# A one-core kernel of a recurrent attention layer and a routed feed-forward layer: setup, weight preparation, step slots and the order of the SyncE queue rearranged

## The chip, the cores and the metric

One core of a Trainium2 chip runs the whole kernel. The time is that of one execution in microseconds (us); several executions were timed, and one more was recorded by the hardware profiler. Engines are called PE (TensorE, matmul), ACT (ScalarE), DVE (VectorE), POOL (GpSimd) and SP (SyncE, here only a queue of DMA issues).

## The reference

Both layers work on x of 8 x 1024 tokens of 128 channels. "Layernorm" has neither scale nor shift.

```
# attention part, on layernorm(x); 16 heads of width 8, decay w per head
r, k, v = shifted mixes of x times Wr, Wk, Wv ;  g = gelu(mix times Wg)
per chunk of Q steps:  y = (r k * Wmat) v + (r state) * decay ;  state = decay * state + (k * decay) v
yn = groupnorm(y) * ln_w + ln_b ;  x1 = x + layernorm(yn * g @ Wo)
# feed-forward part, on h = layernorm(x1)
shared = gelu(h @ Wfc_s + bfc_s) @ Wproj_s + bproj_s
gate   = top 2 of 8 of softmax(h @ Wr), renormalised
routed = sum over experts e of gate_e * (gelu(h @ Wfc[e] + bfc[e]) @ Wproj[e] + bproj[e])
out = x1 + layernorm(shared + routed)
```

## The kernel before

The 8192 tokens are 16 tiles of 512. A tile goes through the attention part (projections `a_prj` and `a_g` on PE, evictions `a_ev` on ACT, `a_kr` and eight outer products `a_kv` on POOL into buffers `kv`, eight Toeplitz matmuls `a_toep` on PE, eight `a_prod` on DVE), then the group norm and output product, then the router (`b_xl` on DVE writes `xhl`; `b_xT` on SP transposes it by DMA into `xTt`; `b_lg`, `route`, `place`). POOL scatters the rows of `xhl` to `rows` in memory by expert (`scatter`). The last tile of each of six groups (tiles 1, 4, 8, 12, 14, 15) also runs `blocks`, twelve small DVE instructions that write the table `tbl` of the group's 128-row blocks.

The feed-forward part is cut into 60 units of 512 rows: 16 shared units (one for each tile, on `xTt`) and 44 routed units of four blocks each. `x_load` on SP loads a routed unit's four blocks by DMA transposes from `rows` into `xX`; `fc` and `proj` run on PE, `gelu` and `evict` on ACT; `y_store` on SP writes the result (`yw`) back. At the end POOL gathers two rows for each token (`gather`), DVE combines them, and ACT, POOL and DVE do the last norm (`f_sq`, `f_rs`, `f_out`), and SP stores (`f_store`).

Order. Every engine's program is one loop over the same 361 slots (`for z in SLOTS`). A step of tile t stands at slot 16 t + its constant (`Z_...`); a unit with number m has `fc` in slots 4 m to 4 m + 3, `proj` in 4 m + 4 to 4 m + 7, `evict` in 4 m + 8 and `y_store` in 4 m + 9. The slots only fix the order on each engine; the engines meet by semaphores alone, and each executes in order. What one engine has in one slot follows the order in which the loop's body names it. On SP that was:

```
t: a_xT(t)      LOAD_AT: x_load(k), four transposes      STORE_AT: y_store(n)      u: b_xT(u)
```

The loads of unit k are in slot 4 m' + 1, m' being the number of the routed unit two before. `b_xT` (slot 41 + 16 u) feeds the shared unit and `b_lg` of tile u, both at slot 44 + 16 u. One wait of PE matters below: `a_toep(t, 1)`, at slot 16 t + 16, first waits with `past(pe, "t_n", NT * sum(u <= t - 2 for u in LAST))` until `blocks` of tile t - 2 is through, since both use bank `bkT1`.

The weights of the nine experts (the shared one first) are prepared in slots 4 to 55, one each 6 slots: SP loads (`w_load`), POOL subtracts a row (`w_sub`), SP loads the bias into the row that this freed (`w_bias`), ACT makes the high halves (`w_fc_hi`), POOL the low halves (`w_low`), ACT centres the second weight (`w_proj`). Ahead of the loop stand the constants, the decay matrices `toep` and the mixed weights `wm`.

## Time and profile before

| what | value |
|---|---|
| timed runs, median of 3 | 944.12 us (938.81 to 944.46) |
| the profiled execution | 937.3 us, of it 935.6 us from first to last instruction |
| PE busy / DVE / POOL / ACT | 80% / 62% / 57% / 46% of the span |
| granted clock of PE, mean | 0.929 of full speed |
| chain that ended last, by engine | PE 32%, SP's queue 23%, DVE 19%, issue 10%, DMA 7% |

"Busy" is the time in which an engine executes; the chain is followed back from the last instruction through what released each step. The clock has two levels, 2.4 GHz (1.0) and 1.2 GHz (0.5). The profiled execution is 0.7% shorter than the median of the timed runs.

### The profile page before, as it was taken

The page shows a single profiled execution, that of the slowest core. Times are in us where ns is not written, and L with a number is a line of the kernel's source. Part 1 is how long each engine was busy: PE and PEld are TensorE (multiplying, and loading weights), DVE is VectorE, ACT ScalarE, POOL GpSimd, SP SyncE. Part 2 cuts the span into 40 slices and gives each one's busy share as a digit, 9 for nine tenths or more (in the row PEclk, how much of TensorE's full clock was granted, in tenths as well). Part 3 has the DMA queues.
Part 4 walks back from the last instruction along what each step waited for, and adds up shares of the span by engine and source line. Part 5 has one row for each costly group of instructions (what it writes and reads, how often), then busy time and mean ns, then how long its engine had stood idle before and what let it go on. Part 6 is the DMA issues. An engine that isn't in the chain of part 4 may idle for free.

```text
span 935.6 us, 20950 instructions
## 1 busy us (share of the span) xinstructions
PE 752.2 (80%) x6172; PEld 611.1 (65%) x6172; DVE 576.1 (62%) x1782; ACT 432.8 (46%) x1063; POOL 532.0 (57%) x594
## 2 busy tenths in 40 slices
PE   1366676879899998989899898889997979998830
PEld 1144353658778795868778696868785868887720
DVE  3487796987768686868869376948783330102221
ACT  3546655345554544545555355345542434344310
POOL 4257455555564566675465737684655455356553
PEclk9989797889999998999999899999998989999975
DMA  6643534244461346354243615251335343445531
GB/s 185 178 132 117 125 134 147 68 127 138 135 193 42 114 136 192 97 142 119 86 115 91 161 40 138 61 158 47 102 98 149 89 125 104 106 101 136 149 109 42
DMA packets 175550, 110.57 MB, mean 118 GB/s; under 512 B 96707, under 2 KB 149067, under 8 KB 175446
## 3 DMA queue, kind: packets, MB, share of 16 engines
q1 hardware_dynamic: 167254, 92.44, 34.4%
q0 software_dynamic: 8192, 16.79, 6.6%
q8 instruction: 59, 0.97, 0.5%
q14 instruction: 45, 0.37, 0.1%
HBM read 24.22 MB, written 65.01 MB: 95 GB/s over the span
## 4 chain that ended last, share of the span: by engine, by line
PE 32%; SPq 23%; DVE 19%; issue 10%; DMA 7%; POOL 6%; ACT 3%; POOLq 0%; DVEq 0%; ACTq 0%
PE bank L1222 31%; SPq L426 12%; DMA xTt<-xhl 4%; SPq L440 3%; DVE prod L902 3%; POOL yg L614 3%; DVE y L912 3%; SPq L405 2%; SPq L433 2%; SPq L396 2%; POOL rows L597 2%; SPq L389 1%; DMA yg<-in_L_ffn_bfc 1%; DVE y L911 1%; DVE xres L956 1%
## 5 line engine op out<-in xcount | busy, mean ns | idle before, releaser
L1222 PE MATMUL bank<-wexp,hid 128*128 (+1 forms) x1920 | 266.1, 283 | 5.0 <-ACT yw L741 4.4
L1222 PEld LDWEIGHTS bank<-wexp,hid 128*128 128x128 f32 x1920 | 246.5, 195 | 16.3 <-issue 7.7
L735 ACT ACTIVATE hid<-bank 128x512 f32<-128x512 f32 x240 | 141.0, 594 | 191.2 <-PE bank L1222 178.6
L1222 PE MATMUL bank<-kv,toep 128*128 128x256 f32 x512 | 143.5, 407 | 29.9 <-DVE prod L902 15.7
L1222 PE MATMUL bank<-xX,wexp 128*128 128x128 f16 x2112 | 152.4, 220 | 3.6 <-ACT hid L735 1.6
L597 POOL DMA_INDIRECT rows<-xhl,slots x128 | 127.9, 999 | 43.9 <-issue 36.7
L614 POOL DMA_INDIRECT yg<-rows,slots x128 | 125.1, 978 | 46.0 <-issue 36.7
L573 POOL TENSOR_TENSOR kv<-rkv 128x512 f32<-128x512 f32 x128 | 135.3, 1072 | 12.2 <-PE bank L1222 12.0
L1222 PEld LDWEIGHTS bank<-xX,wexp 128*128 x2112 | 126.5, 98 | 16.2 <-issue 5.5
L1222 PEld LDWEIGHTS bank<-kv,toep 128*128 128x128 f32 x512 | 93.0, 200 | 47.4 <-issue 28.7
L1222 PE MATMUL bank<-xTt,wexp 128*128 128x512 f16 x192 | 60.0, 427 | 45.6 <-DMA xTt<-xhl 34.1
L902 DVE TENSOR_TENSOR prod<-bank,rkv 128x512 f32<-128x512 f32 x128 | 87.0, 680 | 8.8 <-PE bank L1222 7.7
L911 DVE TENSOR_REDUCE y<-prod 128x32 f32<-128x256 f32 x128 | 79.1, 618 | 5.8 <-DVE prod L902 0.5
L912 DVE TENSOR_REDUCE y<-prod 128x32 f32<-128x256 f32 x128 | 77.7, 607 | 0.0
L1093 DVE SCALAR_TENSOR_TENSOR acc<-yg,gk,acc 128x128 f32<-128x128 f32 x128 | 35.0, 347 | 64.0 <-DMA acc<-shared 36.2
L1222 PE MATMUL bank<-wa_lo,xta 128*128 128x384 f16 x128 | 45.2, 353 | 31.3 <-DMA xta<-xha 21.8
L1222 PE MATMUL bank<-wa_hi,xta 128*128 128x384 f16 x256 | 67.9, 350 | 0.0
L1101 DVE SCALAR_TENSOR_TENSOR ob<-acc,frs,xres 128x128 f32<-128x128 f32 x64 | 23.7, 433 | 61.4 <-POOL frs L535 61.4
L658 ACT ACTIVATE rkv<-bank 128x384 f32<-128x384 f32 x64 | 30.8, 489 | 55.4 <-PE bank L1222 55.2
L741 ACT ACTIVATE yw<-bank 128x512 f32<-128x512 f32 x60 | 35.8, 597 | 42.8 <-PE bank L1222 36.4
L1222 PEld LDWEIGHTS bank<-xTt,wexp 128*128 128x128 f16 x192 | 15.1, 102 | 60.8 <-issue 35.3
L533 POOL TENSOR_SCALAR ave<-amv 128x4 f32<-128x4 f32 x16 | 3.1, 192 | 90.5 <-DVE amv L861 90.3
(184 smaller groups left out, 1074.9 us busy)
## 6 DMA issues: line engine op xcount, KB each, us to landing
rows<-zeros SPq DMA_DIRECT2D x140, 256.0 KB, 2.6
rows<-yw SPq DMA_DIRECT2D x176, 64.0 KB
shared<-yw SPq DMA_DIRECT2D x64, 64.0 KB
acc<-shared SPq DMA_DIRECT2D x16, 256.0 KB
out<-ob SPq DMA_DIRECT2D x16, 256.0 KB, 2.4
xres<-in_L_attn_x SPq DMA_DIRECT2D x7, 512.0 KB, 7.3
xX<-rows SPq DMA_TRANSPOSE x176
yg<-in_L_ffn_Wfc SPq DMA_DIRECT2D x8, 256.0 KB, 2.7
```

The costliest lines, as they stand in the source:

```text
L426: sp.dma_start_transpose(dst[:, b], rows_of[g][bass.ds(v, P), :].bitcast(F16))\
L573: pool.tensor_tensor(kv[n % 3][:, :].rearrange("p (f n m) -> p f n m", n=N, m=N), k.unsqueeze(3).to_broadcast([P, 2 * Q, N, N]), v.unsquee ...
L597: pool.indirect_dma_start(out=rows_of[g].bitcast(F16), out_offset=bass.IndirectOffsetOnAxis(ap=slots[:, 2 * Q * u + i:2 * Q * u + i + 1], ...
L614: pool.indirect_dma_start(out=yg[u % 2][:, P * i:P * (i + 1)], out_offset=None, in_=rows_of[g], in_offset=bass.IndirectOffsetOnAxis(ap=slo ...
L658: return act.activation(o, i, ACT.Copy, scale=scale)
L735: act.activation(hid[:, n % 2, j, :], bkF[j % 2][:, :], ACT.Gelu_apprx_tanh, scale=FC_DESCALE)\
L741: act.activation(yw[n % 2][:, :], bkP[:, :], ACT.Copy, scale=PROJ_DESCALE).then_inc(s["y_ev"], 1)
L902: dve.tensor_tensor(prod[n % 2][:, :].rearrange("p (f n m) -> p f n m", n=N, m=N), bkT[n % 2][:, :].rearrange("p (f n m) -> p f n m", n=N, ...
L911: dve.tensor_reduce(y4[:, 2 * p], p5[:, 0], AX.X, ALU.add)
L912: dve.tensor_reduce(y4[:, 2 * p + 1], p5[:, 1], AX.X, ALU.add).then_inc(s["a_red"], 1)
L1093: dve.scalar_tensor_tensor(out=a, in0=yg[u % 2][:, (Q * k + q) * P:(Q * k + q + 1) * P], scalar=gk[:, 2 * Q * u + Q * k + q:2 * Q * u + Q ...
L1222: return pe.matmul(o, lhsT, rhs, start=start, stop=stop, **k)
```

## The change

- **Setup.** ACT evicts the transposed weights ahead of the decay exponentials, and the exponentials are split around the first tile's normalisation; the first tile's statistics, `a_rstd(0)` and `nmr(0)` come first; the preparation of biases, Wo and router weights stands behind the first tile's steps; `wrt` is subtracted in slot 5. PE's waits ahead of the first projection are for `wa_low` and `setup_ev` alone. Seven loads of x that stood ahead of SP's loop are spread over slots 12, 44, ... 204.
- **Expert weights.** One each 8 slots from slot 10 to 78; the bias row is loaded together with the other 127 rows, so that `w_bias` and its wait are gone; `w_proj` comes ahead of `w_fc_hi`.
- **Steps.** Statistics of the next tile move from slot 0 to -7, its `a_rstd` from 1 to -4 (now ahead of `a_kr`); `kv` has five buffers, and the products are issued up to two a slot; `b_xl` moves to 41, `blocks` from 47 to 49, the scatter from 54 to 52. The output stores of tiles 7 to 14 come 5 to 16 slots earlier, and so do most of their gathers.
- **SP's queue.** `b_xT` is ahead of `x_load` in its slot; `x_load` issues one block a slot; a shared unit is stored by one DMA in place of four.

```diff
-Z_STATS, Z_RSTD, Z_NMR, Z_XN, Z_XL, Z_XT, Z_EDGE, Z_PRJ, Z_G = 0, 1, 2, 3, 4, 5, 7, 8, 12
-Z_KR, Z_RT, Z_KVM, Z_ST, Z_INT, Z_KV, Z_TOEP, Z_RS, Z_Y = 13, 14, 15, 16, 17, 14, 15, 16, 24
+Z_STATS, Z_RSTD, Z_NMR, Z_XN, Z_XL, Z_XT, Z_EDGE, Z_PRJ, Z_G = -7, -4, 0, 1, 3, 4, 6, 8, 12
+Z_KR, Z_RT, Z_KVM, Z_ST, Z_INT, Z_TOEP, Z_RS, Z_Y = 13, 14, 15, 16, 17, 15, 16, 24
+Z_KV = (14, 14, 15, 15, 16, 17, 18, 19)
 Z_SQ, Z_GN, Z_YN, Z_YNT, Z_ZT, Z_ZZ, Z_O, Z_OSQ, Z_ORS, Z_X1 = 25, 26, 28, 29, 30, 31, 32, 33, 34, 35
-Z_XST, Z_XRS, Z_XN2, Z_XL2, Z_XT2, Z_LG, Z_ROUTE, Z_RANK, Z_PLACE = 36, 37, 38, 40, 41, 44, 45, 46, 47
-Z_SCAT = 54
-PREP0, PREP_STEP = 4, 6
+Z_XST, Z_XRS, Z_XN2, Z_XL2, Z_XT2, Z_LG, Z_ROUTE, Z_RANK, Z_PLACE = 36, 37, 38, 41, 41, 44, 45, 46, 47
+Z_BLOCKS, Z_SCAT = 49, 52
+PREP0, PREP_STEP = 10, 8
 
...
-    z = 16 * LAST[g] + Z_SCAT + 5
-    put(LOAD_AT, max(z, 4 * UNIT_M[X_NO[k - 2]] + 1) if k >= 2 else z, k)
+    z = 16 * LAST[g] + Z_SCAT + 6
+    loaded = max(z, 4 * UNIT_M[X_NO[k - 2]] + 1, loaded + BLK) if k >= 2 else z + BLK * k
+    for b in range(BLK):
+        put(LOAD_AT, loaded + b, (k, b))
...
+        KB = 5
+        kv = [sb(f"kv{i}", [P, TOK]) for i in range(KB)]
...
+                sp.dma_start(w_fc[i % 2][P - 1:P, :], bfc[e:e + 1, :] if e < E else bfc_s.rearrange("(a c) -> a c", a=1))\
+                  .then_inc(s[f"w_in{i % 2}"], 16)
...
-            def w_bias(i):
-                e = E if i == 0 else i - 1
-                sp.wait_ge(s["w_sub"], i + 1)
-                sp.dma_start(w_fc[i % 2][P - 1:P, :], bfc[e:e + 1, :] if e < E else bfc_s.rearrange("(a c) -> a c", a=1))\
-                  .then_inc(s[f"w_row{i % 2}"], 16)
...
-            def x_load(k):
+            blocks_at = {}
+
+            def x_load(k, b):
                 n = X_NO[k]
                 g, i = UNITS[n][1:]
-                if i == 0:
-                    sp.wait_ge(s["t_n"], NT * (g + 1))
-                    past_tiles(sp, "disp", LAST[g] + 1, 16 * 2 * Q)
-                if k >= XB:
-                    sp.wait_ge(s["b_fc"], J * (X_NO[k - XB] + 1))
+                if b == 0:
+                    if i == 0:
+                        sp.wait_ge(s["t_n"], NT * (g + 1))
+                        past_tiles(sp, "disp", LAST[g] + 1, 16 * 2 * Q)
+                    if k >= XB:
+                        sp.wait_ge(s["b_fc"], J * (X_NO[k - XB] + 1))
+                    blocks_at[k] = row_regs(g, i, 0)
                 dst = xX[k % XB][:, :].rearrange("p (k h t) -> p k h t", k=BLK, h=2)
-                for b, v in enumerate(row_regs(g, i, 0)):
-                    sp.dma_start_transpose(dst[:, b], rows_of[g][bass.ds(v, P), :].bitcast(F16))\
-                      .then_inc(s[f"u_in{k % XB}"], 16)
+                sp.dma_start_transpose(dst[:, b], rows_of[g][bass.ds(blocks_at[k][b], P), :].bitcast(F16))\
+                  .then_inc(s[f"u_in{k % XB}"], 16)
...
-                    for b in range(BLK):
-                        sp.dma_start(shared_of[UNITS[n][1]][:, qs(b)], yw[n % 2][:, qs(b)])\
-                          .then_inc(s[f"y_st{n % 2}"], 16)
+                    sp.dma_start(shared_of[UNITS[n][1]], yw[n % 2][:, :]).then_inc(s[f"y_st{n % 2}"], 16)
...
-            w_load(0)
-            w_load(1)
-            for b in range(1, B):
-                sp.dma_start(xd[:, b, :, :], xv[:, b, :, :]).then_inc(s[f"x_in{b + 1}"], 16)
             for z in SLOTS:
+                for b in range(1, B):
+                    if z == 32 * b - 20:
+                        sp.dma_start(xd[:, b, :, :], xv[:, b, :, :]).then_inc(s[f"x_in{b + 1}"], 16)
                 t = tile_at(z, Z_XT)
                 if t is not None:
                     a_xT(t)
-                for k in LOAD_AT.get(z, ()):
-                    x_load(k)
+                u = tile_at(z, Z_XT2)
+                if u is not None:
+                    b_xT(u)
+                for k, b in LOAD_AT.get(z, ()):
+                    x_load(k, b)
                 for n in STORE_AT.get(z, ()):
                     y_store(n)
-                u = tile_at(z, Z_XT2)
-                if u is not None:
-                    b_xT(u)
-                for i in range(EXP):
-                    if z == PREP0 + PREP_STEP * i + 1:
-                        w_bias(i)
-                    if z == PREP0 + PREP_STEP * i + 5 and i + 2 < EXP:
+                if z == Z_XT:
+                    w_load(1)
+                for i in range(EXP - 2):
+                    if z == PREP0 + PREP_STEP * i + 6:
                         w_load(i + 2)
...
-            pool.wait_ge(s["rest_in"], 16 * 2)
-            pool.tensor_tensor(wrt[:, :], wrt[:, :], wrtb[:, :], ALU.subtract).then_inc(s["r_sub"], 1)
...
                 for p in range(HP):
-                    t = tile_at(z, Z_KV + p)
+                    t = tile_at(z, Z_KV[p])
                     if t is not None:
                         a_kv(t, p)
                 for i in range(EXP):
...
+                if z in (2, 3):
+
+                    half = slice((z - 2) * HP, (z - 1) * HP)
+                    pool.wait_ge(s["toep_e"], half.stop)
...
+                if z == 5:
+                    pool.wait_ge(s["rest_in"], 16 * 2)
+                    pool.tensor_tensor(wrt[:, :], wrt[:, :], wrtb[:, :], ALU.subtract).then_inc(s["r_sub"], 1)
...
+            act.wait_ge(s["setup_t"], 1)
+            copy(pcol[:, :], bkP[:, 0:NB]).then_inc(s["setup_ev"], 1)
+            for i in (V_, R_, K_, G_):
+                act.wait_ge(s["setup_t"], 5)
+                copy(wst[:, i, :], (bkA, bkB, bkC, bkT0)[i][:, 0:C]).then_inc(s["setup_ev"], 1)
...
                 if z == Z_XN:
+                    decays(range(HP // 2))
                     act.wait_ge(s["wmix"], 2)
                     copy(wa_hi[:, :, :, :], wm, W_SCALE).then_inc(s["wa_ev"], 1)
+                    decays(range(HP // 2, H))
+                    act.wait_ge(s["setup_t"], 6)
+                    copy(wo_t[:, :], bkT1[:, 0:C]).then_inc(s["setup_ev"], 1)
+                if z == Z_G + 1:
                     act.wait_ge(s["br_n"], 3)
                     copy(b_view, bprow.rearrange("p (e c) -> p e c", c=C), W_SCALE).then_inc(s["br_hi"], 1)
+                    act.wait_ge(s["r_sub"], 1)
+                    copy(wrt_hi[:, :], wrt[:, :], W_SCALE).then_inc(s["late_ev"], 1)
...
                 for i in range(EXP):
                     if z == PREP0 + PREP_STEP * i + 1:
+                        w_proj(i)
+                    if z == PREP0 + PREP_STEP * i + 3:
                         w_fc_hi(i)
-                    if z == PREP0 + PREP_STEP * i + 3:
...
+            nmr(anm, amv, ars, "a_rs", "a_nmr", 0)
             dve.wait_ge(s["setup_ev"], 5)
 
...
             for z in SLOTS:
+                u = tile_at(z, Z_XL2)
+                if u is not None:
+                    b_xl(u)
...
                 u = tile_at(z, Z_PLACE)
                 if u is not None:
                     place(u)
-                    if u in LAST:
-                        blocks(LAST.index(u))
+                u = tile_at(z, Z_BLOCKS)
+                if u in LAST:
+                    blocks(LAST.index(u))
...
-            pe.wait_ge(s["setup_ev"], 6)
             for z in SLOTS:
...
                     t = tile_at(z, Z_PRJ + q)
                     a_int(t)
                 if z == Z_TOEP:
                     pe.wait_ge(s["toep_d"], H)
+                    pe.wait_ge(s["setup_ev"], 6)
+                    pe.wait_ge(s["set_a"], 4)
                 for p in range(HP):
                     t = tile_at(z, Z_TOEP + p)
                     if t is not None:
...
                     b_ynT(u)
+                if z == Z_O:
+                    pe.wait_ge(s["late_lo"], 3)
                 u = tile_at(z, Z_O)
                 if u is not None:
...
```

The order of PE's instructions is the same in both kernels. Three places where the order changes; first the setup, on two engines.

DVE, setup, from the end of `a_stats(0)`; `hid` holds the mixed weights here, `xX` the bias rows, `anm` is what the first normalisation on ACT waits for. Before:

```order
L861 BN_AGGR amv<-ast 128x2 [waits a_st] x4
L1116 TENSOR_REDUCE hid<-hid 128x16 [waits setup_ev]
L1118 SCALAR_TENSOR_TENSOR hid<-hid 128x128 [waits set_d]
L1123 TENSOR_TENSOR hid<-hid,pcol 128x512 [waits setup_ev,set_d]
L1126 TENSOR_TENSOR hid<-hid 128x512 [waits wmix]
L1130 TENSOR_REDUCE hid<-xX 64x9 [waits br_in]
L1132 SCALAR_TENSOR_TENSOR xX<-hid,xX 64x1152 [waits br_n]
L1136 TENSOR_TENSOR xX<-xX 64x1024 [waits br_n]
L1139 TENSOR_REDUCE om<-wo_t 128x1 [waits setup_ev]
L1141 SCALAR_TENSOR_TENSOR wo_t<-om,wo_t 128x128 [waits set_d]
L1144 SCALAR_TENSOR_TENSOR wrt_lo<-wrt,wrt_hi 128x8 [waits late_ev]
L865 SCALAR_TENSOR_TENSOR anm<-amv,ars 128x4 [waits a_rs]
```

After:

```order
L869 BN_AGGR amv<-ast 128x2 [waits a_st] x4
L1124 TENSOR_REDUCE hid<-hid 128x16 [waits setup_ev]
L1126 SCALAR_TENSOR_TENSOR hid<-hid 128x128 [waits set_d]
L873 SCALAR_TENSOR_TENSOR anm<-amv,ars 128x4 [waits a_rs,set_d]
L1132 TENSOR_TENSOR hid<-hid,pcol 128x512 [waits setup_ev]
L1135 TENSOR_TENSOR hid<-hid 128x512 [waits wmix]
L879 SCALAR_TENSOR_TENSOR xha<-xn,xha 128x512 [waits a_xh]
L1155 SCALAR_TENSOR_TENSOR wa_lo<-hid,wa_hi 128x1024 [waits wa_ev]
L1159 SCALAR_TENSOR_TENSOR toep<-ident,lwb,toep 128x128 [waits toep_m] x16
L1163 TENSOR_REDUCE hid<-xX 64x9 [waits br_in]
L1165 SCALAR_TENSOR_TENSOR xX<-hid,xX 64x1152 [waits br_n]
```

The norm's `anm` moves ahead of the mixed weights, and the work on biases, Wo and the diagonals of `toep` behind the low halves `wa_lo`; `wrt_lo` is not in this stretch any more.

POOL, setup, from the masking of `toep` (`yg` and `wexp` are expert weights, `kend` and `rpow` the decayed keys and rows of tile 0). Before:

```order
L650 AFFINE_SELECT toep<-toep 128x2048 [waits toep_e]
L543 TENSOR_TENSOR yg<-yg,acc 128x512 [waits w_in0]
L548 TENSOR_TENSOR wexp<-yg,wexp 128x512 [waits w_hi,w_sc]
L543 TENSOR_TENSOR yg<-yg,acc 128x512 [waits w_in1]
L548 TENSOR_TENSOR wexp<-yg,wexp 128x512 [waits w_hi,w_sc]
L559 TENSOR_TENSOR kend<-rkv,wend 128x16x4x8 [waits a_ev]
L559 TENSOR_TENSOR rpow<-rkv,wpow 128x16x4x8
L573 TENSOR_TENSOR kv<-rkv 128x512 [waits a_ev]
L573 TENSOR_TENSOR kv<-rkv 128x512 x2
L543 TENSOR_TENSOR yg<-yg,acc 128x512 [waits w_in0]
L533 TENSOR_SCALAR ave<-amv 128x4 [waits a_mv,a_xn]
```

After:

```order
L651 AFFINE_SELECT toep<-toep 128x1024 [waits toep_e] x2
L656 TENSOR_TENSOR wrt<-wrt,wrtb 128x8 [waits rest_in]
L541 TENSOR_TENSOR yg<-yg,acc 127x512 [waits w_in0]
L531 TENSOR_SCALAR ave<-amv 128x4 [waits a_mv,a_xn]
L533 TENSOR_TENSOR ars<-ave,neghalf 128x4 [waits a_ve]
L558 TENSOR_TENSOR kend<-rkv,wend 128x16x4x8 [waits a_ev]
L558 TENSOR_TENSOR rpow<-rkv,wpow 128x16x4x8
L572 TENSOR_TENSOR kv<-rkv 128x512 [waits a_ev]
L572 TENSOR_TENSOR kv<-rkv 128x512
L547 TENSOR_TENSOR wexp<-yg,wexp 128x512 [waits w_hi,w_sc]
L572 TENSOR_TENSOR kv<-rkv 128x512 x3
```

The second expert's two steps have left; the second tile's `ave` and `ars` now stand ahead of tile 0's `kend`, and wait for `a_mv`.

DVE where tile 4 closes its group. Before (from the last instruction of `blocks`; `kvm`, `state` and `prod` are tile 6's attention steps):

```order
L1080 SCALAR_TENSOR_TENSOR tbl<-exf,rof 1x8x4 [waits t_n]
L877 TENSOR_TENSOR kvm<-bank,heads 128x512 [waits a_int,a_KV_ps]
L951 TENSOR_TENSOR zz<-zT,gT 128x512 [waits b_o,b_zT]
L856 BN_STATS ast<-xres 128x6 [waits a_mv,x_in4]
L856 BN_STATS ast<-xres 128x6 x3
L861 BN_AGGR amv<-ast 128x2 [waits a_st,a_nmr,a_ve]
L861 BN_AGGR amv<-ast 128x2 [waits a_st] x3
L892 SCALAR_TENSOR_TENSOR state<-kvm,wl 128x128 [waits a_stt,a_kvm]
L892 SCALAR_TENSOR_TENSOR state<-state,wl,kvm 128x128 [waits a_stt] x2
L902 TENSOR_TENSOR prod<-bank,rkv 128x512 [waits a_red,a_toep]
```

After (from the last instruction of `place`):

```order
L1039 CAST slots<-slf 128x8 [waits r_n]
L885 TENSOR_TENSOR kvm<-bank,heads 128x512 [waits a_int,a_KV_ps]
L959 TENSOR_TENSOR zz<-zT,gT 128x512 [waits b_o,b_zT]
L873 SCALAR_TENSOR_TENSOR anm<-amv,ars 128x4 [waits a_rs]
L900 SCALAR_TENSOR_TENSOR state<-kvm,wl 128x128 [waits a_stt,a_kvm]
L900 SCALAR_TENSOR_TENSOR state<-state,wl,kvm 128x128 [waits a_stt] x2
L910 TENSOR_TENSOR prod<-bank,rkv 128x512 [waits a_red,a_toep]
L919 TENSOR_REDUCE y<-prod 128x4x8 [waits a_prod,b_ynT]
L920 TENSOR_REDUCE y<-prod 128x4x8
L1063 TENSOR_SCALAR cnt_i<-bank 1x8 [waits b_cnt]
```

`blocks` (its first instruction writes `cnt_i`) now stands behind `kvm`, `zz`, `state` and the first product of tile 6.

SP around `b_xT` of tile 6 (L413; L426 and L429 are loads of blocks, L440 and L441 row stores). Before:

```order
L396 TENSOR_LOAD tbl
L397 ISA
L440 ISA [waits y_ev]
L440 DMA rows<-yw 128x128
L440 ISA
L440 DMA rows<-yw 128x128
L440 ISA
L440 DMA rows<-yw 128x128
L440 ISA
L440 DMA rows<-yw 128x128
L413 DMA_TRANSPOSE xTt<-xhl 128x8x128 [waits b_lg,b_fc,b_xl]
```

After:

```order
L447 DMA acc<-shared 128x512 [waits w_sub,y_st0]
L429 ISA
L429 DMA_TRANSPOSE xX<-rows 128x2x128
L389 DMA rows<-zeros 128x512
L429 ISA
L429 DMA_TRANSPOSE xX<-rows 128x2x128
L413 DMA_TRANSPOSE xTt<-xhl 128x8x128 [waits b_lg,b_fc,b_xl]
L429 ISA
L429 DMA_TRANSPOSE xX<-rows 128x2x128
L396 TENSOR_LOAD tbl
L397 ISA
L441 ISA [waits y_ev]
```

The transpose `xTt` stood behind the unit's four loads (further up) and its four stores; now single loads stand about it, and the stores behind it.

## Rows read from the trace of the kernel before

**Rows 1.** All waits; columns: engine, line, what ended them; us in total, times, longest.

```profile
PE bank L1222 <- DMA xTt<-xhl: 34.1, 12, 6.1
...
PE bank L1222 <- DMA xta<-xha: 21.8, 1, 21.8
...
PE bank L1222 <- DVE tbl L1080: 9.0, 4, 2.7
...
PE bank L1222 <- ACT rkv L658: 5.0, 2, 4.0
...
PE bank L1222 <- ACT yw L741: 4.4, 6, 1.9
```

**Rows 2.** Timeline, 0 to 65 us; columns: start, length, engine, line, instruction, idle before.

```profile
9.03 0.35 DVE L861 BATCH_NORM_AGGREGATE amv<-ast 128x2 f32<-128x6 f32 x4
...
11.77 4.76 ACT L785 ACTIVATE toep<-hid,lwb 128x128 f32<-128x128 f32 x16
...
17.42 1.33 DVE L1118 SCALAR_TENSOR_TENSOR hid<-hid 128x128 f32<-128x128 f32 x1
...
25.26 0.29 DVE L1141 SCALAR_TENSOR_TENSOR wo_t<-om,wo_t 128x128 f32<-128x128 f32 x1
...
25.74 1.65 ACT L664 ACTIVATE xn<-xres,anm,ars 128x128 f32<-128x128 f32 x4 [8.25 <-DVE anm L865]
...
31.66 4.29 DVE L1167 SCALAR_TENSOR_TENSOR toep<-ident,lwb,toep 128x128 f32<-128x128 f32 x16
...
32.65 0.48 PE L1222 MATMUL bank<-wa_lo,xta 128*128 128x384 f16 x1 [21.79 <-DMA xta<-xha]
...
45.14 1.05 POOL L559 TENSOR_TENSOR kend<-rkv,wend 128x512 f32<-128x512 f32 x1
...
51.99 0.68 DVE L902 TENSOR_TENSOR prod<-bank,rkv 128x512 f32<-128x512 f32 x1
...
64.98 0.33 PE L1222 MATMUL bank<-wa_lo,xta 128*128 128x384 f16 x1
```

**Rows 3.** Timeline, tile 10's transpose.

```profile
516.44 0.68 DVE L973 SCALAR_TENSOR_TENSOR xhl<-xn,xhl 128x512 f16<-128x512 f32 x1
...
521.41 5.71 SPq L426 DMA_TRANSPOSE xX<-rows  x4
...
529.82 1.25 SPq L413 DMA_TRANSPOSE xTt<-xhl  x1
...
533.06 1.44 PE L1222 MATMUL bank<-xTt,wexp 128*128 128x512 f16 x3 [4.31 <-DMA xTt<-xhl]
```

**Rows 4.** Two tile periods; each engine's busy us (instructions), granted clock, DMA share, GB/s.

```profile
308.85:347.50 38.65, 37.44 (x323) 31.49 (x323) 29.82 (x94) 21.10 (x44) 22.27 (x24) 1.00 0.42 114
347.50:391.42 43.92, 40.20 (x322) 32.11 (x322) 31.36 (x94) 21.20 (x45) 29.92 (x33) 0.92 0.45 130
```

**Rows 5.** Timeline, where the routing group of tiles 2 to 4 is closed.

```profile
283.31 0.15 DVE L1055 TENSOR_SCALAR cnt_i<-bank 1x8 int32<-1x8 f32 x1 [0.65 <-PE bank L1222]
...
286.04 0.67 DVE L877 TENSOR_TENSOR kvm<-bank,heads 128x512 f32<-128x512 f32 x1
...
286.26 1.85 PE L1222 MATMUL bank<-kv,toep 128*128 128x256 f32 x4 [2.32 <-DVE tbl L1080]
...
288.65 0.74 DVE L892 SCALAR_TENSOR_TENSOR state<-state,wl,kvm 128x128 f32<-128x128 f32 x2
...
289.31 0.68 DVE L902 TENSOR_TENSOR prod<-bank,rkv 128x512 f32<-128x512 f32 x1
...
290.44 0.62 DVE L911 TENSOR_REDUCE y<-prod 128x32 f32<-128x256 f32 x1 [0.46 <-DVE prod L902]
```

**Rows 6.** Timeline, the tail.

```profile
906.81 1.88 SPq L440 DMA_DIRECT2D rows<-yw  x4
...
907.96 0.31 ACT L748 ACTIVATE ob<-acc 128x128 f32<-128x128 f32 x1 [8.92 <-DVE acc L1093]
...
910.16 1.05 POOL L614 DMA_INDIRECT yg<-rows,slots  x1 [5.59 <-DMA rows<-yw]
```

133 lines of the change are left out of this document (62 added, 71 removed).

## The prediction

> **What bounds the kernel now.** I read the list of waits first, then the timeline at the few places where PE waits, then the windows of single tiles. PE is busy in 80% of the span, and from 200 us to 870 us it is the engine that all others wait for, so a microsecond taken off its waits there is one off the span. The list [rows 1] says which waits are worth something: 34.1 us on the transpose `xTt`, in 12 pieces; 21.8 us in one piece on the first tile's `xta`, the whole setup; 9.0 us on `tbl`, four pieces, one for each group that is closed while the attention part still runs; 5.0 us on evictions and 4.4 us on unit evictions. POOL's long waits for ACT at the weight preparation are on an engine with slack, and count only where a product of keys and values is queued behind them. Before 180 us the attention chain and DVE bound the tiles; there PE's share says little.
>
> **The change part by part.** All sums go against the profiled execution, 937.3 us (0.7% under the median of 944.1).
>
> *Setup, up to the first projection.* DVE has the statistics at 9.38 us, but ACT normalises only at 25.74, having waited for `anm`, which stands on DVE behind mixed weights, biases and Wo [rows 2]. After the change `anm` waits only for POOL's reciprocal root and DVE's two centring steps, both through by about 11.8; ACT reaches `xn` at 11.9, behind `wend`, which in the trace ends just ahead of the exponentials' start at 11.77 (the same work is ahead of it, the exponentials are not). From `xn` to PE's first projection the trace has 32.65 - 25.74 = 6.9 us, so the projection comes at 18.8: **13.8 us earlier**. The low halves that PE now also waits for must be there: 14.2 (norm done) + 4 of 16 exponentials at 0.3 + 1.0 + 1.2 = 17.7, in time. The seven loads of x that leave SP's prologue cost nothing either way; at slots 12, 44, ... SP is idle or has fills, and each is 13 slots ahead of its reader.
>
> *From there to tile 1's first projection.* Before: 64.98 - 32.65 = 32.3 us [rows 2]. Three things stood in the way, ACT's weight preparation among the evictions, POOL's ahead of `kend` (at 45.14), and the statistics ahead of the state. Now POOL's `ave`, `ars` of tile 1 stand ahead of `kend` and wait for DVE, whose queue holds the sixteen diagonals (4.29 us, the second half not before the last exponentials, 11.9 + 2.3 + 1.0 + 4.76 = 20.0, and their masking, 1.0; so to 23.2), bias work (3.9), Wo (0.6) and statistics (1.2): 28.9, and `kend` at 30.2. `kend`, `rpow`, the first product of keys and values and its Toeplitz matmul take 1.05 each, and the state is ready at about the same time: first `prod` at 34.4, where the trace has 51.99. From `prod` to the next tile's projection I keep the trace's 64.98 - 51.99 = 13.0, and add 1.0 for `w_low(0)`, which stands between the second and third product and waits for ACT. That gives 48.4 in place of 64.98: **-16.6 us** with the part above. Bounds: 13.8 if the second part gives nothing, 22 if POOL is not held.
>
> *Slots 24 to 80.* The freed weight row takes the wait for `w_bias` out of ACT's and POOL's queues, two more `kv` buffers and the earlier statistics take POOL's stops out. Of PE's waits there I count the 4.0 of [rows 1]'s 5.0 us on evictions and 2 us of waits on products: **-6**. Between 0 and -12. The weights end at slot 78, two slots ahead of the first routed unit at 80; a wait of up to 2 us there is within that.
>
> *The tile's transpose.* At tile 10 [rows 3], `xhl` is ready at 517.12, SP issues the transpose at 529.82, behind four loads of blocks that take 5.7 us, a shared unit's stores, a routed unit's stores and fills, and PE takes it at 533.06 after 4.31 us of waiting. From `xhl` to the use it needs 0.7 + 1.25 + 2: with the transpose at the head of its slot it is there at 520.4, 8 us before PE asks at 528.7. The same sum for the other tiles with a wait leaves 5 to 8 us of slack everywhere but at tiles 0 and 2, where SP issued at once (3.7 and 2.4 of the 34.1 stay). So 34.1 - 6.1 = 28 us go. Then the clock: the period with the 3.0 us wait of tile 6 has 40.20 us of PE for 322 matmuls at a mean grant of 0.92, the one before it 37.44 for 323 at 1.00 [rows 4]. That is 2.8 us for one stretch at the lower level (1.2 GHz) behind a wait; there are four such stretches and a short one, of which I take 9 us. **-37**; what is late next is the arrival of PE itself. `b_xl` in slot 41 stands behind `a_y`, under 1 us, out of the slack.
>
> *`blocks` two slots later.* This is the term that speaks against the change. PE's `a_toep(t, 1)` waits for `blocks` of tile t - 2. In the trace `blocks` starts at 283.31 and PE is let go at 286.26, after 2.3 us; `kvm`, state and first product follow [rows 5]. In the new order they come first: from `place`'s end (283.31 less the 0.65 for which DVE stood idle for the count), `kvm` and `zz` 1.3, `anm` 0.1, state 1.1, first `prod` and its reductions 2.3, then `blocks` 2.8 = 290.3. PE waits 6.3 us in place of 2.3: **+4.0** each for tiles 6 and 10, about +2 for tile 14, where DVE had longer to stand idle for the count, and +4 for tile 3, before 180 us. Waits of 4 to 6 us had a stretch at the lower clock behind them, 2.3 us each: +7. Together **+17** after 200 us and **+4** before. Bounds: 0, if DVE is far enough ahead; +30 if the product waits in turn.
>
> *SP's other work.* Single loads hide in slots where SP is idle; a shared unit's store saves three issues of 0.5 us on SP. In the tail the store of a unit is behind one load and not four, which takes some 2 of the 4.4 us of `yw` waits. The earlier gathers do not start earlier, since tile 13's wait for their group's last store, but the last unit's store is now also behind tile 14's output store. That one follows the squares at 907.96 [rows 6] by 1.1 + 1.2 + 1.1 and so issues at about 911.5, where the last store stood at 906.81: 5 later, less 2 for POOL's queue, which is then free of `f_rs`. **+3 - 2 = +1**, bounds -3 and +6.
>
> Sum: -16.6 - 6 + 4 - 37 + 17 + 1 = -37.6, so 937.3 - 37.6 = 899.7 profiled. A timed median stood 0.7% above its profile; I take half of that and forecast **903 us**.
>
> **The rivals.**
> - *The later `blocks` is free* (DVE has the first product done by the time of PE's count). Without the 21 us: 882. For it: DVE stands idle at the count at all four places. Against: `state` and `prod` depend on PE's own results of that slot.
> - *The transpose's gain turns into another wait.* DVE is 30 us busy in a tile of 39; if router, norm and product steps are late next, PE waits for them. With a third of the 37 left: 903 + 25 = 928. Against: 5 to 8 us of slack at each.
> - *Slower: single loads come late.* A unit's last block is now issued 3 slots later, with 4 slots to its matmuls in place of 7. A unit's loads take SP 5.7 us [rows 3] and its stores some 2 more, nearly what PE takes for a routed unit. If SP's queue lags PE by more than 5 us, each of the 44 units waits; 2 us each is 88 us, less the 38: 990. It decides from the point at which output stores, which now come closer together, block SP. Against: the queue has idle time after each unit in the trace.
> - *It does not do what it says.* SP may reach slot 41 late, held by a store's wait for ACT or an output store's for DVE, so that `xTt` is issued as late as before, while the waits on `tbl` grow; and the last expert's `w_low` (slot 78) may hold PE at slot 80 for what the setup has won. 937.3 + 21 less a rest of 20: within 1% of 944. Against: SP was free at tiles 0 and 2 when `xhl` was done.
> - *A shared port.* DVE's centring step took 1.33 us while POOL masked `toep`, the same form 0.29 at 25.26 [rows 2]. Products packed into six slots hit `kvm` and state; two of them, 1 us each, in the four tiles that DVE bounds, is 8 us: 911. The Trainium skill (SBUF — State Buffer, "SBUF: two separate sides") tells it as an exclusive lock of the pair of ports that DVE and GpSimd share.
>
> **How the numbers follow.** Forecast 0.50 (890 to 916), `blocks` free 0.19, gain turned into waits 0.13, shared port 0.07, no change 0.06, slower 0.05. To hold 8 in 10 the range reaches over the free `blocks` and a part of the third case: 878 to 926. Faster by over 1% is all but the last two and a little: 0.89; same 0.06; slower 0.05. A measurement of this kernel tells about 1% from no change.
>
> **What would show it.** The first projection at 19 us and the second tile's at 48; SP's `xTt` transpose within 0.1 us of `xhl`'s end and no PE wait on it after 200 us; four waits of PE on `tbl`, 4 to 6 us each, with the lower clock behind them; the last gather some 3 us later against PE's end than before. It is wrong if PE waits for `xX` (loads late), if the `tbl` waits stay at 2 us, or if PE waits for DVE's products after 200 us.

## The result and the profile after

The changed kernel takes **950.15 us** (median of 6 runs, 947.26 to 951.73) beside 941.8 us for the kernel before on the same chips. The ratio is **1.0118, 95% interval 1.0078 to 1.0157**: slower by 1.2%, where the forecast was 903 us and faster. The profiled execution took 951.16 us, its span 949.4.

Where the time went is plain once each tile's first projection is read off in both traces. The changed kernel starts 9.4 us ahead (23.21 against 32.65 us) and is still 6.7 ahead at tile 3 (134.58 against 141.29). At tile 4 it is 6.1 behind (189.24 against 183.11), at tile 15 it is 23.7 behind (688.81 against 665.07), and from there to the end it wins back 9.9 (260.59 against 270.53 us).

The list of waits of PE after, its main entries (columns as in [rows 1]; line 1233 is line 1222 of before):

```profile
PE bank L1233 <- DVE tbl L1088: 25.2, 4, 8.7
PE bank L1233 <- DMA xTt<-xhl: 24.2, 3, 12.1
PE bank L1233 <- ACT hid L739: 23.7, 15, 6.1
PE bank L1233 <- DMA xta<-xha: 18.6, 2, 12.3
PE bank L1233 <- DVE prod L910: 12.6, 11, 3.2
PE bank L1233 <- DVE slots L1039: 8.6, 5, 2.4
...
PE bank L1233 <- POOL kend L558: 7.3, 4, 2.4
PE bank L1233 <- DVE pos L1028: 5.2, 2, 3.0
PE bank L1233 <- DVE asg L1009: 4.9, 2, 4.1
PE bank L1233 <- ACT rkv L662: 4.0, 2, 2.0
```

Against [rows 1], the transposes' twelve waits have become three. Two of these are longer than any before, and both fall while experts' weights are being loaded. The waits on `tbl` have nearly tripled, and `slots`, `pos` and `asg`, the router's steps on DVE, are nearly new (18.7 us, 2.2 before). Experiments 4 to 6 tie the last two kinds to steps that moved, experiments 1 to 3 the first to an edit that the forecast had taken for a small gain. The waits on `hid`, ACT's results in the feed-forward part (13.2 us before), come up in experiment 7.

**The weight load.** SP's queue while the weights of one expert are loaded, of the kernel after and then of the kernel before (start, length of the issue, line, transfer):

```profile
89.27 0.26 SPq L369 DMA_DIRECT2D yg<-in_L_ffn_Wfc  x1
89.58 3.58 SPq L370 DMA_DIRECT2D acc<-in_L_ffn_Wfc  x1
93.20 0.64 SPq L372 DMA_DIRECT2D yg<-in_L_ffn_bfc  x1
93.89 0.38 SPq L375 DMA_DIRECT2D yg<-in_L_ffn_Wproj  x1
95.45 4.82 SPq L413 DMA_TRANSPOSE xTt<-xhl  x1
```

```profile
98.47 0.37 SPq L372 DMA_DIRECT2D yg<-in_L_ffn_Wfc  x1
98.88 0.46 SPq L374 DMA_DIRECT2D acc<-in_L_ffn_Wfc  x1
99.38 0.43 SPq L377 DMA_DIRECT2D yg<-in_L_ffn_Wproj  x1
...
104.08 1.23 SPq L413 DMA_TRANSPOSE xTt<-xhl  x1
```

The instruction right behind the first load holds SP for 3.58 us; its twin of before took 0.46. It is the same transfer in both; what differs is the load ahead of it, of 127 rows in place of 128. The transpose that follows takes 4.82 us to issue in place of 1.23. All nine such instructions take 3.3 to 4.5 us. The rows above hold the transpose of tile 0. At tile 1 the same pattern gives PE its longest wait on a transpose (issued at 143.91, landed 8.9 us later):

```profile
152.90 1.01 PE L1233 MATMUL bank<-xTt,wexp 128*128 128x512 f16 x2 [12.12 <-DMA xTt<-xhl]
```

**The group close.** What answers to [rows 5] is the group of the same tiles, on DVE and then on PE:

```profile
288.06 0.69 DVE L885 TENSOR_TENSOR kvm<-bank,heads 128x512 f32<-128x512 f32 x1
...
291.01 0.68 DVE L910 TENSOR_TENSOR prod<-bank,rkv 128x512 f32<-128x512 f32 x1
...
292.84 0.14 DVE L1063 TENSOR_SCALAR cnt_i<-bank 1x8 int32<-1x8 f32 x1
...
295.45 0.18 DVE L1088 SCALAR_TENSOR_TENSOR tbl<-exf,rof 1x32 int32<-1x32 f32 x1
```

```profile
295.78 2.04 PE L1233 MATMUL bank<-kv,toep 128*128 128x256 f32 x4 [6.32 <-DVE tbl L1088]
```

The order is the one that the change asks for (`kvm` and the first product, then `cnt_i` to `tbl`), and PE waits 6.3 us, the figure of the forecast. The windows of the undisturbed period before it and of this one, in the columns of [rows 4], show the clock behind such a wait:

```profile
232.16:271.26 39.10, 37.72 (x325) 31.42 (x324) 31.81 (x94) 21.11 (x44) 22.93 (x25) 1.00 0.57 143
271.26:319.61 48.35, 40.79 (x324) 34.08 (x323) 34.32 (x106) 21.43 (x45) 22.54 (x25) 0.89 0.41 117
```

One matmul fewer takes PE 3.1 us more, at a mean grant of 0.89 in place of 1.00: PE stands idle and then runs a stretch at the lower level (the four Toeplitz matmuls right behind the wait take 2.04 us, later groups of four 1.08).

**The router's steps.** In the period of tile 8, DVE and then POOL (it is the router of tile 6 that runs there):

```profile
370.67 6.77 DVE L998 TENSOR_TENSOR dl<-top 128x4 f32<-128x4 f32 x1
377.37 0.17 DVE L1000 CAST tif<-tix 128x32 f32<-128x32 uint32 x1
```

```profile
370.25 1.05 POOL L558 TENSOR_TENSOR kend<-rkv,wend 128x512 f32<-128x512 f32 x1
371.25 1.05 POOL L558 TENSOR_TENSOR rpow<-rkv,wpow 128x512 f32<-128x512 f32 x1
372.26 5.16 POOL L572 TENSOR_TENSOR kv<-rkv 128x512 f32<-128x512 f32 x5
381.60 1.20 POOL L572 TENSOR_TENSOR kv<-rkv 128x512 f32<-128x512 f32 x1 [4.18 <-PE bank L1233]
```

`dl` is a difference of four numbers a partition. It takes 0.14 us in half of the tiles, and here 6.77. It ends at 377.44, and POOL's unbroken run of seven instructions ends at 377.42. PE then takes `asg` after a wait of 4.12 us. The longest `dl` of before is 2.95 us.

The other long cases end in the same way. `prp`, a later product of the router, takes 4.47 us in one tile, and the end of POOL's run is at 427.48 where `prp` ends at 427.57:

```profile
423.10 4.47 DVE L1034 TENSOR_TENSOR prp<-oh,pos 128x64 f32<-128x64 f32 x1
```

```profile
421.30 6.18 POOL L572 TENSOR_TENSOR kv<-rkv 128x512 f32<-128x512 f32 x6
```

The `dl` at 555.01 and the `prp` at 605.59 (4.41 and 3.79 us) end 0.03 and 0.08 us behind such a run, and so does the long `dl` of before (364.46 to 367.40, POOL's run to 367.38, three products in it and not five or six).

### The profile page after: what moved, and what is told of

Same layout as the page of the kernel before. It is cut to its first block, busy times and chain, and to the rows that moved or that the text cites. A ratio compares the mean times of both kernels' runs of the same rounds, so it can differ in the third digit from the quotient of the medians.

```text
span 949.4 us, 20904 instructions
## 1 busy us (share of the span) xinstructions
PE 757.2 (80%) x6172; PEld 616.8 (65%) x6172; DVE 617.6 (65%) x1782; ACT 431.7 (45%) x1063; POOL 534.2 (56%) x595
## 4 chain that ended last, share of the span: by engine, by line
PE 49%; DVE 19%; SPq 11%; issue 8%; POOL 5%; DMA 4%; ACT 3%; POOLq 0%; DVEq 0%; ACTq 0%
PE bank L1233 48%; SPq L429 4%; POOL yg L613 4%; DMA xTt<-xhl 2%; DVE ob L1109 2%; SPq L441 2%; DVE dl L998 2%; DVE prod L910 1%; DVE prp L1034 1%; DVE y L920 1%; SPq L370 1%; DVE zz L959 1%; DMA xta<-xha 1%; DVE oh L1004 1%; DVE tix L995 1%
## 5 line engine op out<-in xcount | busy, mean ns | idle before, releaser
L1233 PE MATMUL bank<-kv,toep 128*128 128x256 f32 x512 | 148.8, 419 | 47.7 <-DVE tbl L1088 25.2
L1233 PE MATMUL bank<-xX,wexp 128*128 128x128 f16 x2112 | 155.6, 223 | 15.7 <-ACT hid L739 11.2
L1233 PEld LDWEIGHTS bank<-xX,wexp 128*128 x2112 | 129.0, 99 | 29.5 <-issue 18.7
L1233 PEld LDWEIGHTS bank<-kv,toep 128*128 128x128 f32 x512 | 95.7, 206 | 66.6 <-issue 41.9
L1233 PE MATMUL bank<-xTt,wexp 128*128 128x512 f16 x192 | 56.4, 405 | 36.7 <-DMA xTt<-xhl 24.2
L1109 DVE SCALAR_TENSOR_TENSOR ob<-acc,frs,xres 128x128 f32<-128x128 f32 x64 | 28.6, 508 | 62.3 <-POOL frs L533 62.3
L531 POOL TENSOR_SCALAR ove<-oss 128x4 f32<-128x4 f32 x16 | 3.1, 194 | 107.2 <-ACT zT L716 107.2
L745 ACT ACTIVATE yw<-bank 128x512 f32<-128x512 f32 x60 | 35.8, 597 | 50.4 <-PE bank L1233 49.7
```

The costliest lines, as they stand in the source:

```text
L745: act.activation(yw[n % 2][:, :], bkP[:, :], ACT.Copy, scale=PROJ_DESCALE).then_inc(s["y_ev"], 1)
L1109: dve.scalar_tensor_tensor(out=ob[u % 2][:, qs(q)], in0=acc[u % 2][:, qs(q)], scalar=frs[:, q:q + 1], in1=chunk_of(xres, u, q), op0=ALU.mu ...
L1233: return pe.matmul(o, lhsT, rhs, start=start, stop=stop, **k)
```

## The experiments

Ratios are to the kernel before, run beside it on the same chip, with 95% intervals; 0.001 is 0.94 us. The changed kernel stands at 1.0118. By the intervals a difference of two such ratios is good to some 4 to 7 us. Lines of an edit that only fit a semaphore count to the number of loads are left out of the diffs below (`...`).

**1. `split_load`: the 127 rows in two loads.**

```diff
-                sp.dma_start(w_fc[i % 2][0:P - 1, :], src[0:P - 1, :]).then_inc(s[f"w_in{i % 2}"], 16)
+                for r in ((0, 112), (112, P - 1)):
+                    sp.dma_start(w_fc[i % 2][r[0]:r[1], :], src[r[0]:r[1], :]).then_inc(s[f"w_in{i % 2}"], 16)
...
```

> The changed kernel, but each expert's first weight load of 127 rows is written as two loads, of 112 rows and of 15. Theory A (the 127-row load is what costs the time before 190 us: in the changed kernel SP stands 3.3 to 4.5 us in the load issued behind it, where the kernel before has 0.43 us, and the transposes issued next take 4.4 to 4.8 us to issue and 8.9 us to land): the instruction behind falls back to about 0.4 us, the first projection comes at 20 and not at 23.2 us, PE's waits on xTt fall from 24.2 us in 3 to about 8, tile 4's first projection comes at about 172 instead of 189.2, and the time falls from 950 to 935 to 940. Rival B (the transposes are late because fills and loads of any shape crowd the queues there): issue and waits stay, time within 3 us of 950. Rival C (the time moves to the next wait before 190 us, on DVE's products or on tbl): waits on xTt go, tile 4's projection still comes after 183.

Measured: 0.9936 (0.9915 to 0.9957), 17 us off the changed kernel. Theory A, near on every point: waits on `xTt` 10.2 us (8 expected), tile 4's projection at 171.45 (172), the first projection at 18.61 (20). SP's queue at the same expert as above:

```profile
86.21 0.83 SPq L370 DMA_DIRECT2D yg<-in_L_ffn_Wfc  x2
87.09 0.38 SPq L371 DMA_DIRECT2D acc<-in_L_ffn_Wfc  x1
87.52 0.28 SPq L373 DMA_DIRECT2D yg<-in_L_ffn_bfc  x1
87.84 0.39 SPq L376 DMA_DIRECT2D yg<-in_L_ffn_Wproj  x1
92.40 1.96 SPq L414 DMA_TRANSPOSE xTt<-xhl  x1
```

**2. `before_127`: the kernel before with such a load.**

```diff
-                sp.dma_start(w_fc[i % 2], wfc[e] if e < E else wfc_s).then_inc(s[f"w_in{i % 2}"], 16)
                 src = wfc[e] if e < E else wfc_s
+                sp.dma_start(w_fc[i % 2][0:P - 1, :], src[0:P - 1, :]).then_inc(s[f"w_in{i % 2}"], 16)
+                sp.dma_start(w_fc[i % 2][P - 1:P, :], src[P - 1:P, :]).then_inc(s[f"w_in{i % 2}"], 16)
...
```

> The kernel before with one edit: each expert's first weight load, of 128 rows, is written as one of 127 rows and one of a single row; the bias row comes later as before. Theory A (a load of 127 rows is what holds SP and what queues behind it): SP's instruction behind these two takes 3 us and more where it has 0.43, and the kernel is slower, ratio 1.005 to 1.02, by waits on xta and xTt before 180 us. Rival B (the single row, the bias, which the changed kernel loads right behind, is what stalls SP): no instruction over 1 us, ratio within 0.3% of 1. Rival C (SP stalls but nothing waits for it in this order): instruction at 3 us, ratio within 0.3% of 1.

Measured: 1.0716 (1.066 to 1.0773), slower by 68 us, far more than theory A's 0.5 to 2%. The instruction behind the 127 rows stands still here too, though it is now a load of one row (for seven of the nine experts it takes 3.2 to 3.9 us, once 8.15, and once the stall falls on the instruction after it):

```profile
94.97 0.39 SPq L373 DMA_DIRECT2D yg<-in_L_ffn_Wfc  x1
95.40 3.43 SPq L374 DMA_DIRECT2D yg<-in_L_ffn_Wfc  x1
98.87 0.36 SPq L375 DMA_DIRECT2D acc<-in_L_ffn_Wfc  x1
```

The first projection comes at 48.20 us, and PE's waits grow on `kv` (19.3 us in all), `kend` (17.5), `rkv` (13.4) and `zT` (12.1): in this order ACT and POOL wait for the weights amid the tile's steps. The trace bears that out: ACT's waits for the bias rows are 85.9 us in 8 where the kernel before has 27.4 in 7 (the longest 16.3 for 8.0), and POOL's for ACT at the same weights 116.3 for 49.7. That a load of 127 rows stalls SP is shown from both sides. That these waits are why the price is four times as high here is a reading of the trace; no run tests it.

**3. `shapes`: which numbers of rows do it** (read from the trace of a single execution). The base is the kernel `three` of experiment 9, which has the two loads of experiment 1; the lines are those that differ from them.

```diff
-                for r in ((0, 112), (112, P - 1)):
+                cut = (112, 112, 126, 120, 96, 64, 111, 113, 124)[i]
+                for r in ((0, cut), (cut, P - 1)):
```

> The kernel with the three repairs, but the 127 rows of the nine weight loads are cut in two at another place each: 112 and 15 rows (twice), 126 and 1, 120 and 7, 96 and 31, 64 and 63, 111 and 16, 113 and 14, 124 and 3. With 112 and 15 the instruction behind takes 0.4 us, behind 127 rows 3.3 to 4.5. Theory A (what counts is the number of rows in a load that do not divide evenly over the 16 engines, and it grows with the rows): 112 and 15 and 96 and 31 at 0.4 to 1 us, 126 and 1, 64 and 63, 111 and 16, 113 and 14 at 2 us and more. Theory B (any load under some size is free, 120 or fewer rows too): only 126 and 1 and 124 and 3 stall. Theory C (even row counts are fine, an odd count of many rows is not): 111 and 16, 113 and 14 stall, 126 and 1 and 124 and 3 do not. Read from SP's issue times; the total is of no account here.

Measured: only 113 and 14 rows stall, at the eighth load; 126 and 1, 120 and 7, 96 and 31, 111 and 16, 124 and 3 do not (0.65 to 0.77 us for both issues), and 64 and 63 hardly (1.11). The place in the order does not do it: the eighth load of `split_load`, 112 and 15 rows, takes 0.82. The cut at 111 and the cut at 113:

```profile
104.42 0.66 SPq L371 DMA_DIRECT2D yg<-in_L_ffn_Wfc  x2
105.12 0.41 SPq L372 DMA_DIRECT2D acc<-in_L_ffn_Wfc  x1
...
127.28 3.07 SPq L371 DMA_DIRECT2D yg<-in_L_ffn_Wfc  x2
130.40 0.78 SPq L372 DMA_DIRECT2D acc<-in_L_ffn_Wfc  x1
...
134.62 4.37 SPq L415 DMA_TRANSPOSE xTt<-xhl  x1
```

None of my three theories holds: 111 is odd and large and does no harm. 127 and 113 are the two counts above 31 that no number from 2 to 16 divides. The Trainium skill (DMA: Bandwidth & Descriptors, "Why a DMA increments its semaphore by 16 and not by 1") has the rule: a load is spread over the largest number of engines, up to 16, that divides its rows, and it names 127 partitions as a case for one engine. By that rule 113 gets one engine, 111 three, 124 four, 63 nine. The nine loads agree with it as far as the large ones go (31 rows get one engine by it too, and did not stall), though no row here shows the engines one by one, and 113 rows were tried once.

**4 and 5. `kv_spread` and `after_kb3`: POOL's products.**

```diff
-Z_KV = (14, 14, 15, 15, 16, 17, 18, 19)
+Z_KV = (14, 15, 16, 17, 18, 19, 20, 21)
```

> The changed kernel, but the eight products of keys and values on POOL stand one a slot again (slots 14 to 21, five buffers kept). Theory D (POOL's products, packed into slots 14 to 19, run against DVE's router steps of slots 45 to 49: dl takes 1459 ns each in place of 651, prp 995 in place of 302, asg 503 in place of 193, and PE waits for asg, pos and slots 16.8 us where the kernel before has 2.2): dl back under 0.8 us, these waits under 4 us, DVE's busy time 617.6 down to about 585, time 950 down to 935 to 942 with the lower clock behind the waits. Rival E (these waits come from DVE's order, the later blocks and the earlier statistics, and not from POOL): DVE's durations fall but PE's waits stay, time within 4 us of 950. Rival F (products now come late for the Toeplitz matmuls): PE waits on kv, slower than 950.

```diff
-        KB = 5
+        KB = 3
```

> The changed kernel with one edit: three buffers for the products of keys and values and not five; their slots stay 14 to 19. In the changed kernel DVE's dl of tile 8, 128x4 elements, took 6.77 us, from 370.67 until 377.44, while POOL worked through kend, rpow and five products without a stop, 370.25 to 377.42; in the kernel before, with three buffers, the longest dl took 2.95. Theory A (DVE gets the memory only where POOL stops, and the five buffers let POOL run through seven instructions): longest dl and prp under 3.5 us, waits of PE on asg and pos under 3 us, ratio 1.000 to 1.007 where the changed kernel has 1.012. Rival B (the slots matter, not the buffers: one product a slot gave 0.9949): ratio 1.010 to 1.014. Rival C (fewer buffers make the products late): ratio over 1.015.

Measured: 0.9949 (0.9928 to 0.9970) and 0.9901 (0.9876 to 0.9926), 16 and 20 us off the changed kernel. With three buffers the waits on `asg` and `pos` are down to 0.7 and 0.2 us, and `slots` has 3.0; one product a slot brings `asg`, `pos` and `slots` to 8.5, where theory D had under 4. So the way POOL's products are packed is what holds the router. The rest of the gain is PE's clock: its busy time, for the same 6172 matmuls, falls from 757.2 to 749.7 and 748.0 us. But theory A's reading in `after_kb3` is only half right, and the gain is more than the 0.5 to 1.2% that it expected: the longest `dl` is still 4.35 us (at 540.43; it ends 0.02 us behind POOL's run), and in the period of tile 8 it is 0.15. POOL's run there is now this:

```profile
367.59 1.06 POOL L558 TENSOR_TENSOR kend<-rkv,wend 128x512 f32<-128x512 f32 x1
368.59 1.06 POOL L558 TENSOR_TENSOR rpow<-rkv,wpow 128x512 f32<-128x512 f32 x1
369.60 3.11 POOL L572 TENSOR_TENSOR kv<-rkv 128x512 f32<-128x512 f32 x3
373.68 1.07 POOL L572 TENSOR_TENSOR kv<-rkv 128x512 f32<-128x512 f32 x1 [0.97 <-PE bank L1233]
```

It has five in a row and not seven, then a gap, and `dl` (at 365.87) is through before it starts. Whether a `dl` or a `prp` falls into a run depends on how far POOL and DVE have drifted apart in that tile.

**6. `blocks_47`: the group close first again.**

```diff
-Z_BLOCKS, Z_SCAT = 49, 52
+Z_BLOCKS, Z_SCAT = 47, 52
```

> The changed kernel, but blocks stands in slot 47 again, right behind place, ahead of kvm, state and the first products. Theory G (my term of the forecast: four waits of PE on tbl, 25.2 us in the changed kernel against 9.0 before, each with a stretch at the lower clock behind it): tbl waits about 9 to 12 us, time 950 down to 930 to 937. Rival H (the waits on tbl only move to the product behind it, since DVE does the same work in either order): PE waits on prod or state grow by what tbl loses, time within 4 us of 950.

Measured: 0.9946 (0.9921 to 0.9970), 16 us off. Waits on `tbl` 9.5 us; `prod` grows by 1.3 us only. Theory G.

**7 and 8. `scatter_54` and `four_loads`: scatter and single loads.**

```diff
-Z_BLOCKS, Z_SCAT = 49, 52
+Z_BLOCKS, Z_SCAT = 49, 54
-    z = 16 * LAST[g] + Z_SCAT + 6
+    z = 16 * LAST[g] + Z_SCAT + 4
```

> The changed kernel, but scatter, fills and the gathers that hang on them are 2 slots later again (first loads of blocks in slot 58 as in the changed kernel). Theory I (in the tail the squares of the output, moved ahead of unit evictions, hold ACT for gathers on POOL: PE waits for hid 12.4 us in 4 behind 689 us, 6.1 the longest, against 2.8 before): these waits fall to about 3 us, time 950 down to 940 to 944. Rival J (the earlier gathers are what lets the last store out 2.8 us behind PE's last matmul, where the kernel before has it 9.4 us behind): the waits fall but the last store comes late again, time within 3 us of 950.

```diff
-        put(LOAD_AT, loaded + b, (k, b))
+        put(LOAD_AT, loaded, (k, b))
```

> The changed kernel, but a routed unit's four loads of blocks stand in one slot again, behind the tile's transpose. Theory A (single loads cost and give nothing where SP is idle; the transposes are ahead of them either way): ratio within 0.4% of the changed kernel's 1.012. Rival B (single loads come late: PE waits for xX 2.4 us in 3 in the changed kernel): ratio 1.005 or less. Rival C (four loads in a row hold the stores behind them): ratio 1.02 or more.

Measured: 1.0128 (1.0091 to 1.0164) and 1.0157 (1.0104 to 1.0211). The first is rival J's outcome: waits for `hid` fall to 13.9 us, but those on `xX` rise from 2.4 to 12.2. So the waits for `hid` do hang on where scatter and gathers stand (12.4 us of them behind 689 us, 2.8 before), but taking them away gains nothing in sum. The second is theory A, within the interval.

**9. `three`: repairs 1, 4 and 6 together.**

> The changed kernel with the three repairs together: the weight load split in 112 and 15 rows, the products of keys and values one a slot, blocks in slot 47. One by one they gave ratios to the kernel before of 0.9936, 0.9949 and 0.9946, where the changed kernel has 1.0118: 1.8, 1.7 and 1.7 per cent each. Theory A (three separate waits, each on PE's path): the gains add, ratio 0.955 to 0.965, some 900 us, waits of PE on tbl under 10 us, on xTt under 11, on asg, pos and slots under 9. Rival B (what one repair frees the next wait takes): ratio 0.97 to 0.985.

Measured: **0.9569** (0.9520 to 0.9618), 899.8 us. The single gains sum to 0.0523, together they are 0.0549: they add, as theory A has it. Waits on `tbl` (9.5 us) and on the router (8.5) are as it expected, those on `xTt` a little over (12.7 for 11).

**10 and 11. `before_ahead` and `three_behind`: the transpose's place.** The first puts `b_xT` ahead of the loads in the kernel before, the second puts it back behind loads and stores in `three`.

```diff
+                u = tile_at(z, Z_XT2)
+                if u is not None:
+                    b_xT(u)
                 for k in LOAD_AT.get(z, ()):
                     x_load(k)
                 for n in STORE_AT.get(z, ()):
                     y_store(n)
-                u = tile_at(z, Z_XT2)
-                if u is not None:
-                    b_xT(u)
```

> The kernel before with one edit: in a slot SP issues the tile's transpose xTt ahead of the loads of blocks and the unit's stores. This is the term of the forecast taken at 37 us (34.1 us of waits on xTt down to about 6, and 9 us of the clock). Theory A (the term stands): waits on xTt 6 to 8 us, ratio 0.960 to 0.970. Rival B (loads and fills that stand right behind in the queue slow the transpose's landing, or PE waits for hid, tbl or the router instead): waits on xTt fall, ratio 0.975 to 0.99. Rival C (nothing): ratio within 0.5% of 1.

> The kernel with the three repairs, but the tile's transpose xTt stands behind the loads of blocks and the unit's stores again. Theory A (the transpose's place is worth the same 27 us here as in the kernel before, where moving it ahead gave ratio 0.9704): ratio 0.983 to 0.990, waits on xTt 30 us or so. Rival B (single loads already take what stood ahead of it): ratio 0.965 or less.

Measured: 0.9704 (0.9644 to 0.9764), 28 us; and 0.9652 (0.9596 to 0.9708), so 8 us in `three`. The list of waits of `before_ahead`:

```profile
PE bank L1314 <- DVE y L945: 15.0, 4, 6.6
PE bank L1222 <- ACT hid L735: 13.0, 11, 1.3
...
PE bank L1222 <- DMA xTt<-xhl: 8.1, 4, 2.8
...
PE bank L1222 <- ACT yw L741: 6.1, 6, 2.4
...
PE bank L1222 <- DVE asg L1001: 3.6, 2, 2.4
```

Against [rows 1], 26 us are off the waits on `xTt`, about as theory A of this run had it. `y` has 4.3 us more, `asg` 3.3 and `yw` 1.7, and all waits of PE together are 18 us less. The mean clock is 0.931 against 0.929, and PE's busy time fell from 752.2 to 749.4 us: the clock gave back 3 us at most. That it did not give more because of the waits that stand in the place of the old ones fits these rows and is not tested. (The two profiled executions differ by 21 us; the 28 are those of the ratio, good to 6.) `three_behind` is its rival B: 17.4 us of waits on `xTt` in place of 12.7, and not 30.

**12. `three_four_behind`: in `three`, four loads in one slot and the transpose behind them** (edits 8 and 11 together).

> The kernel with the three repairs, with the whole order of SP's loads undone: a unit's four loads in one slot, and the tile's transpose behind them and behind the unit's stores. Theory A (single loads had already done most of what moving the transpose ahead does: with single loads the transpose's place was worth 0.8% only, 0.9652 against 0.9569, in the kernel before 3.0%): waits on xTt 30 us or so, ratio 0.980 to 0.990. Rival B (the transpose's place is worth less here because tbl, router and the clock behind their waits take the gain back): ratio 0.963 to 0.972, waits on xTt under 22 us.

Measured: 0.9712 (0.9684 to 0.9740), waits on `xTt` 21.7 us in 7. So the whole of SP's order is worth 0.0143, or 13 us, in `three`, 8 of it by the transpose's place and 6 by the single loads. The intervals leave each part good to 6 or 7 us, the sum to 5. That is half of the 28 us that the transpose's place alone was worth in the kernel before, and by the numbers it is rival B's outcome: single loads had done only a part. What takes the rest back is not tested. In the changed kernel itself no run measured it.

**13 to 16. The attention steps in their old slots, and the best version.**

```diff
-Z_STATS, Z_RSTD, Z_NMR, Z_XN, Z_XL, Z_XT, Z_EDGE, Z_PRJ, Z_G = -7, -4, 0, 1, 3, 4, 6, 8, 12
+Z_STATS, Z_RSTD, Z_NMR, Z_XN, Z_XL, Z_XT, Z_EDGE, Z_PRJ, Z_G = 0, 1, 2, 3, 4, 5, 7, 8, 12
```

> The kernel with the three repairs, but statistics, root, norm, low half and transpose of the attention input stand in slots 0 to 5 and the edge in 7 again, as before (for tile 0 the statistics stay early). Theory A (they have slack on both sides; the setup's gain comes from its own order): ratio within 0.4% of 0.957. Rival B (the earlier statistics are what takes POOL's and DVE's stops out of the tiles that are bound by attention, before 180 us): tile 4's first projection comes 4 us and more after 167.5, ratio 0.962 and more. Rival C (they are in the router's way now: PE waits 4.5 us for asg): ratio 0.953 or less.

> The changed kernel with one edit: statistics, root, norm, low half and transpose of the attention input in slots 0 to 5 and the edge in 7, as before (tile 0's stay early). With the three repairs this same edit gave ratio 0.9458 in place of 0.957. Theory A (the earlier steps hold POOL ahead of kend, PE's waits on kend 13.2 against 2.0 us, and stand in DVE's way ahead of asg; that is a cost of its own beside the three): ratio 0.995 to 1.005, where the changed kernel has 1.012, tile 1's projection at about 51 in place of 55.1. Rival B (where the long weight load and the late blocks are left in, the earlier steps hide behind them): ratio 1.008 or more.

> The same kernel as three_steps once more, in five rounds on another chip: the three repairs and the attention steps in their old slots. If 0.9458 stands, the ratio is 0.940 to 0.952; if it was that chip's, 0.953 and more, no better than the three repairs alone.

> The kernel with the three repairs and the attention steps in their old slots, with three buffers for the products and not five. There dl still takes 4.59 us at the longest. Theory A: longest dl under 3 us, waits of PE on asg and slots 8.6 us down to about 4, ratio 0.938 to 0.943 in place of 0.9454. Rival C (PE's waits on kv, 4.8 to 6.3 us, grow by as much or more): ratio 0.945 to 0.955.

Measured: `three_steps` (this edit on `three`) **0.9458** (0.9403 to 0.9513), `repaired` (the same kernel on another chip) **0.9454** (0.9426 to 0.9481), **888.0 us**; `after_steps` (on the changed kernel) 1.0076 (1.0046 to 1.0106); `repaired_kb3` (three buffers as well) 0.9470 (0.9447 to 0.9494), no gain: with one product a slot the longest `dl` stays at 4.6 us, where theory A expected under 3. Theory A of `three_steps`, that these steps have slack, is wrong: they cost about 10 us in `three` (11, good to 5, by `repaired`). In the changed kernel it is 4 us, good to 5, so not clear of nothing; tile 1's projection stays where it was (55.44 us, 55.11), as rival B of `after_steps` has it, which expected the long load to hide them. Waits on `kend` tell part of it, in `three` first, then in `three_steps`:

```profile
PE bank L1234 <- POOL kend L559: 13.2, 4, 7.3
```

```profile
PE bank L1234 <- POOL kend L559: 2.0, 3, 0.8
```

The root of the next tile's statistics, now ahead of `kend` on POOL, waits for DVE (in `three` 7.9 us in the first tile's period, 11.0 in the next), and `kend` with it. `repaired` beats both kernels of this study, by 5.5% the kernel before.

**17. `three_tail`: the tail's squares, root and output three slots later in `three`.**

```diff
-        spots = (tail, tail + 6, tail + 7, tail + 8, tail + 9)
+        spots = (tail, tail + 6, tail + 10, tail + 11, tail + 12)
...
-    done.append(before[-1])
+    done.append(before[-1] - (3 if 16 * step + 9 >= ZTAIL else 0))
```

> The kernel with the three repairs, but in the tail the squares, root and output of a tile stand three slots later, and with them behind more unit evictions on ACT. Theory A (the waits of PE for hid behind ACT's wait for gathers, 9.2 us in 3, longest 6.5, are on the path): these go to about 2 us, ratio 0.947 to 0.952. Rival B (the end is set by the gathers and stores, which come when they came before): ratio within 0.3% of 0.957.

Measured: 0.9615 (0.9554 to 0.9676), no gain: waits for `hid` fall by 9.6 us and those on `xX` rise by 10.8.

## Why the prediction was wrong, step by step

*Setup to the first projection (18.8 us forecast).* 23.21 in the changed kernel, 18.61 without the 127-row load. The chain from `anm` to `xn` was right (11.12 and 11.85). The transpose was issued at 17.44 where `xha` was ready at 14.87, since SP was still working through the queue behind the first weight load. Of that queue I had priced the loads of x alone.

*The expert weights (-6 us).* **This is the first step that failed.** The merged bias row was counted only for the wait that it removes, and the load that remained, of 127 rows, was not priced at all, though it is in the diff. It costs 17 us (experiment 1). Nor did the gain of the term come: the waits on evictions (`rkv`) are 4.0 us in 2 in the changed kernel and 5.5 in `split_load`, 5.0 before. From tile 1's projection to tile 4's the kernel before takes 118.1 us, the changed one 134.1, and `split_load` 121.2.

*Products in fewer slots.* **The second.** I had them among the gains of that same term (more buffers), and named the contention as a rival with 8 us and a chance of 0.07, at 1 us for each product met. What it costs is 16 to 20 us (experiments 4 and 5), because a DVE step can wait out the rest of POOL's run, and PE stands behind it. The Trainium skill (SBUF — State Buffer, "SBUF: two separate sides") tells of a lock held for one instruction; the `dl` shown above outlasted the better part of seven, and five more long steps ended with POOL's run; the measurement decides.

*The attention steps.* Named as taking POOL's stops out; they put one in, ahead of `kend`. That stop I had priced for the first tile and left out for the others. My `kend` at 30.2 was near (31.66), but from `kend` to the first `prod` it is 5.0 us in the changed kernel (4.2 forecast), and to the next tile's projection another 18.5 (14.0): it comes at 55.11 us. The 48.4 of the forecast is what the trace shows only with the load split, the other repairs made and the steps in their old slots (48.34).

*The transpose (-37 us).* Its 28 us of waits were right: 26 in `before_ahead`, 28 us of time. Of the 9 us of clock at most 3 were there. I had taken them as freed with the waits, but PE met other waits. And with single loads in the same queue it is worth less: 8 us in `three`, 13 with the single loads themselves.

*`blocks` (+21 us).* Right in kind and near in size: PE waits 6.3, 6.0 and 4.1 us at the three places after 200 us, where 6.3, 6.3 and about 3.4 were forecast, and 8.7 at tile 3, where the forecast's 4 more make 6.7; undone it gives 16 us, 2 of them in PE's busy time, where the forecast had 7 for the clock.

*Tail and SP's other work (+1 us).* Right in sum: from tile 15's projection the end comes 9.9 us sooner, of which the transposes' waits there were 11.5. That is luck, since both parts were off. The last gather was to start some 3 us later against PE's end; it starts 15.0 us behind it where the kernel before has 23.1. And PE's waits for `hid` there grew from 2.8 to 12.4 us, which I had not foreseen. Scatter and single loads: under 0.4% each.

The sum as the runs have it: 899.7 + 17 (load) + 16 to 20 (products) + 4 (steps) + 6 to 9 (clock) - 5 (`blocks`) is 938 to 945, against 951.2 profiled. Some 6 to 13 us stay unassigned; part of them may be the steps, which cost 10 in `three`, and the transpose's worth in the changed kernel is not known. From the other end there is no gap: `three` at 899.8, with load, products and `blocks` put back at 17, 16 and 16, is 949. That `three` takes the 899.7 us of the forecast's sum is chance. It has `blocks` in the old slot, and without that term the forecast stood at 882: it is 18 us over, about what the steps (10) and the clock that did not come (6 to 9) make.

## What to carry to other kernels

Price what an edit leaves behind, not only what it takes away: a load that became one row shorter cost more than the wait that it saved, and the instruction that shows the loss is the one behind it in the queue. Work that is packed tighter on POOL can have its price on DVE, in steps too small to be noticed. And before a gain of clock is counted behind a removed wait, ask what else PE would wait for: one removal gave 3 us of PE's busy time where 9 were counted, two others 7 and 9 where none were.

## What the runs showed of the hardware

- Loads of 127 and of 113 rows, of 2 KB each, held SP's next instructions for 3 to 4.5 us (once 8.2) and the transposes behind them (`xTt` 4.4 to 4.8 us to issue in place of 1.25, landing up to 8.9 us in place of 3.3 at the median of before). Loads of 128, 126, 124, 120, 112, 111, 96 rows and of 31 and fewer did not; 64 and 63 together took 1.11 us.
- A DVE subtraction of 128x4 elements took 0.14 to 6.77 us. In the longest case it ended within 0.02 us of the end of POOL's unbroken run of seven instructions. Five more long DVE steps, in three kernels, took 2.9 to 4.5 us and ended within 0.1 us of such a run's end.
- The transpose's place ahead of loads and stores in SP's queue was worth 28 us in one kernel and 8 us in another, where the loads stand one in a slot (each good to 6 or 7 us).
